# Third attention of a decoder layer: scores computed twice, the second time with keys on partitions, in place of turned probabilities

### What is the reference?

```python
x = _layernorm(x + _L0_attn_ref(x, ...))              # self-attention over 16 heads of 16 channels
x = _layernorm(x + _L0_xattn_ref(ctx_1024, ctx_1024, x, ...))   # cross-attention, one head
x = _layernorm(x + _L0_ffn_ref(x, ...))               # third attention, then a mixture of 8 experts, top 2
...
# in _L0_ffn_ref: 16 heads of 16 channels
h = rmsnorm(X, norm1_w)
q = (h @ wq).reshape(B, S, N_HEADS, D_HEAD)
k = (h @ wk).reshape(B, S, N_HEADS, D_HEAD)
v = (h @ wv).reshape(B, S, N_HEADS, D_HEAD)
scores = jnp.einsum('bshd,bthd->bhst', q, k) * scale
attn = jax.nn.softmax(scores, axis=-1)
ctx = jnp.einsum('bhst,bthd->bshd', attn, v).reshape(B, S, d)
X = X + ctx @ wo
```

### What does the change do?

The queries are projected once (`q3`, 256 wide) and not twice with zeros between the heads; ScalarE copies them from PSUM twice, each time with a mask that zeroes every second head (`q3_0e`, `q3_1e`). The keys are copied twice too, with the mask and with 1/16 in the 16 rows of the other head (`k3_0e`, `k3_1e`). `s3` and the maxima (`max3`) stay; the negated maxima are spread by two copies into `neg_max3`, 16 times for each head. `tm` turns them, and `qs` adds them to the queries, into the rows of the other head. `s3t` then makes the scores again with keys on partitions, less the maximum, and `exp3` takes the exponential from PSUM directly. `sub3`, `t3` and `t3e` are gone. The order and lags of all jobs of `phase_a`, their banks and some numbers of buffers are new, and loads with several buffers have a semaphore for each.

```diff
-BUFS = {"ctx_t": 2, "x_res": 2, "x1": 1, "vo": 1, "x2": 3, "v3": 1}
+BUFS = {"ctx_t": 2, "x_res": 1, "x1": 1, "vo": 1, "x2": 5, "v3": 2}
...
+    "s3_0": (0, 1, 2, 3), "tm_0": (6,), "s3t_0": (0, 1, 2, 3), "pv3_0": (7,), "s3_1": (0, 1, 2, 3),
+    "tm_1": (4,), "s3t_1": (0, 1, 2, 3), "pv3_1": (4,), "out3": (6,), "turn_h2": (7,), "logits": (5,),
...
+    "pe": [("vo", 3), ("o1_0", 2), ("s3_0", 4), ("qx", 3), ("o1_1", 2), ("to1_0", 2), ("sx", 3), ("tm_0", 4),
+        ("s3_1", 4), ("turn_h2", 6), ("to1_1", 2), ("turn_px", 3), ("v3", 4), ("pvx", 3), ("qk1_0", 0),
+        ("s3t_0", 4), ("tm_1", 4), ("out1", 2), ("qk1_1", 0), ("s1_0", 1), ("logits", 6), ("s3t_1", 4),
+        ("out3", 5), ("s1_1", 1), ("pv3_0", 4), ("v1", 0), ("turn_h", 3), ("pv3_1", 4), ("t1_0", 1),
+        ("turn_x1", 2), ("t1_1", 1), ("q3", 3), ("k3", 3)],
...
-                    elif job in ("q3_0", "q3_1", "k3"):
+                    elif job in ("q3", "k3"):
                         after(pe, "h_lo", pair)
-                        mm = to_rows(dst, "w" + job[:2], 2 * int(job[3]) if job[0] == "q" else 0, "h")
+                        mm = to_rows(dst, "w" + job, 0, "h")
...
-                    elif job.startswith("t3_"):
-                        a, i = int(job[3]), int(job[4])
-                        after(pe, f"exp3_{a}{i // 2}", pair)
-                        for h in range(4):
-                            mm = pe.transpose(dst[:, h * S:(h + 1) * S], p3[:, a, 4 * i + h, :], ident[:, :])
+                    elif job in ("tm_0", "tm_1"):
+                        a = int(job[3])
+                        after(pe, f"max3_{a}", pair)
+                        for m in range(NG):
+                            mm = pe.transpose(dst[:, m * S:(m + 1) * S], neg_max3[:, a, m, :], ident[:, :])
+                    elif job in ("s3t_0", "s3t_1"):
+                        a = int(job[4])
+                        after(pe, f"qs_{a}", pair)
+                        after(pe, "k3_1e", pair)
+                        for m in range(NG):
+                            for j in range(HG):
+                                rows = slice(32 * j, 32 * (j + 1))
+                                mm = pe.matmul(dst[:, 512 * j + m * S:512 * j + (m + 1) * S], k3[rows, m, a * S:(a + 1) * S],
+                                               qs[rows, a, m, :], start=True, stop=True)
...
+                        act.activation(p3t[:, a, 4 * j:4 * j + 4, :],
+                                       bank[f"s3t_{a}"][:, 512 * j:512 * (j + 1)].rearrange("p (h n) -> p h n", h=4), ACT.Exp)\
+                           .then_inc(done[job], 1)
...
-                    elif job.startswith("sub3_"):
-                        a, i = int(job[5]), int(job[6])
-                        after(dve, f"max3_{a}", pair)
-                        free(dve, f"t3_{a}{2 * i}", pair)
-                        free(dve, f"t3_{a}{2 * i + 1}", pair)
-                        heads = slice(8 * i, 8 * i + 8)
-                        dve.tensor_tensor(p3[:, a, heads, :], bank[f"s3_{a}"].rearrange("p (h n) -> p h n", h=H)[:, heads, :],
-                                          max3[:, a, heads].unsqueeze(2).to_broadcast([P, 8, S]), ALU.subtract).then_inc(done[job], 1)
+                    elif job in ("qs_0", "qs_1"):
+                        a = int(job[3])
+                        after(dve, f"tm_{a}", pair)
+                        after(dve, "q3_1e", pair)
+                        free(dve, f"s3t_{a}", pair)
+                        dve.tensor_tensor(qs[:, a, :, :], bank[f"tm_{a}"].rearrange("p (m n) -> p m n", m=NG),
+                                          q3[:, :, a * S:(a + 1) * S], ALU.add).then_inc(done[job], 1)
```

More of the change, by code:

```diff
@@ L57 @@
 SCHEDULE = {
[6 rows of a table removed]
-    "act": [("o3_hi", 5), ("sq_h", 3), ("exp3_10", 4), ("norm_h", 3), ("h_hi", 3), ("ctx_hi", 1), ("exp3_11", 4),
[9 rows of a table removed]
[L74 to L77, removed]
[8 rows of a table added]
+        ("x_hi", 0), ("qxe", 3), ("o1hi_0", 2), ("expx", 3), ("h2e", 6), ("pxe", 3), ("o1hi_1", 2),
[7 rows of a table added]
+        ("root_h2", 7), ("sum", 7), ("x_lo", 1), ("ctx_lo", 3)],
+    "sp": [("load_ctx", 3), ("store_v1", 2), ("store_sum", 7), ("load_k1", 2), ("load_q1", 2), ("load_v1", 2),
+        ("store_q1", 1), ("load_x", 0), ("load_res", 2), ("store_h2", 6), ("store_l", 7)],
 }
 BANK = {
[6 rows of a table removed]
[5 rows of a table added]
 }
-BUFS = {"ctx_t": 2, "x_res": 2, "x1": 1, "vo": 1, "x2": 3, "v3": 1}
+BUFS = {"ctx_t": 2, "x_res": 1, "x1": 1, "vo": 1, "x2": 5, "v3": 2}
 JOBS = [job for steps in SCHEDULE.values() for job, _ in steps]
@@ L104 @@
     *((f"qk1_0{e}", f"qk1_1{e}") for e in ("", "e")),
-    *((f"q3_0{e}", f"k3{e}", f"q3_1{e}") for e in ("", "e")),
+    ("q3", "k3"), ("q3_0e", "q3_1e", "k3_0e", "k3_1e"),
     *((f"{n}_0", f"{n}_1") for n in ("s1", "max1", "sub1", "exp1", "den1", "t1", "t1e", "o1", "o1e", "to1", "o1hi", "o1lo",
-                                   "s3", "max3", "pv3", "o3e")),
-    *(tuple(f"{n}_{a}{i}" for a in range(2) for i in range(2)) for n in ("sub3", "exp3")),
-    *(tuple(f"{n}_{a}{i}" for a in range(2) for i in range(4)) for n in ("t3", "t3e")),
+                                   "s3", "max3", "tm", "qs", "s3t", "pv3", "o3e")),
+    tuple(f"exp3_{a}{i}" for a in range(2) for i in range(4)),
 ]
 FAMILY = {job: (job,) for job in JOBS} | {job: family for family in FAMILIES for job in family}
+RINGS = {"load_ctx": "ctx_t", "load_res": "x_res"}
 FILLS = ("load_x", "load_ctx", "load_res")
@@ L157, in phase_a @@
         router = sb("router", [P, DK, E])
-        QW = NG * P
-        widths = {"wqk1": 2 * D, "wv1": D, "wo1": D, "wq3": QW, "wk3": D, "wv3": D, "wo3": D}
+        head_mask = sb("head_mask", [P, 4])
+        widths = {"wqk1": 2 * D, "wv1": D, "wo1": D, "wq3": D, "wk3": D, "wv3": D, "wo3": D}
         scales = {"wq3": DH ** -0.5}
@@ L190, in phase_a @@
         q3 = sb("q3", [P, NG, TOK])
-        k3 = sb("k3", [P, DK, TOK])
+        k3 = sb("k3", [P, NG, TOK])
+        neg_max3 = sb("neg_max3", [P, 2, NG, P])
+        qs = sb("qs", [P, 2, NG, S])
         v3 = sb("v3", [P, BUFS["v3"], 2 * H, 2 * DH])
@@ L195, in phase_a @@
         max3 = sb("max3", [P, 2, H])
-        p3 = sb("p3", [P, 2, H, S])
         p3t = sb("p3t", [P, 2, H, S])
@@ L209, in phase_a, with by_dk @@
         squares = {n: sb(f"squares_{n}", [P, 2]) for n in ("h", "h2")}
[L212 to L217, removed]
+        def by_dk(b):
+            return b.rearrange("p (d n) -> p d n", d=DK)
+        raw = {"wqk1": by_dk(qs[:, :, :, :].rearrange("p a m n -> p (a m n)")), "wv1": o3[:, :, :], "wo1": rden3[:, :, :],
+               "wq3": x3[:, :, :], "wk3": by_dk(p3t[:, 0, 12:16, :].rearrange("p h n -> p (h n)")),
+               "wv3": by_dk(p3t[:, 1, 8:12, :].rearrange("p h n -> p (h n)")),
+               "wo3": by_dk(p3t[:, 1, 12:16, :].rearrange("p h n -> p (h n)"))}
         factor = {n: p3t[:, i // 2, 4 * (i % 2):4 * (i % 2) + 4, :].rearrange("p h n -> p (h n)").rearrange("p (d n) -> p d n", d=DK)
@@ L224, in phase_a @@
         bank = {job: psum[:, 512 * min(b):512 * min(b) + 512 * len(b)] for job, b in BANK.items()}
-        counters = {family: sem(f"{family[0]}_done") for family in sorted(set(FAMILY.values()))}
-        done = {job: counters[FAMILY[job]] for job in JOBS}
+        counters = {family: sem(f"{family[0]}_done") for family in sorted(set(FAMILY.values())) if family[0] not in RINGS}
+        done = {job: counters[FAMILY[job]] for job in JOBS if job not in RINGS}
+        loaded = {job: [sem(f"{job}_{i}") for i in range(BUFS[b])] for job, b in RINGS.items()}
         const_loaded, factor_loaded = sem("const_loaded"), sem("factor_loaded")
@@ L230, in phase_a @@
         raw_hi_done, raw_lo_done = sem("raw_hi_done"), sem("raw_lo_done")
-        factors_ready, product_hi_done, product_lo_done, product_bias_done = (
-            sem(n) for n in ("factors_ready", "product_hi_done", "product_lo_done", "product_bias_done"))
-        zeros_set, ones_set, power_set, slots_filled = sem("zeros_set"), sem("ones_set"), sem("power_set"), sem("slots_filled")
+        factors_ready, product_hi_done, product_done = (sem(n) for n in ("factors_ready", "product_hi_done", "product_done"))
+        zeros_set, ones_set, slots_filled = sem("zeros_set"), sem("ones_set"), sem("slots_filled")
         eps_done, half_step_done = sem("eps_done"), sem("half_step_done")
@@ L238, in phase_a @@
         raw_loaded.update(zip(split_order, ((first_loaded, 16), (second_loaded, 16))))
-        CONSTS = 8
+        CONSTS = 9
         def steps(engine, step):
@@ L247, in after @@
             family = FAMILY[job]
+            if job in loaded:
+                copies = len(loaded[job])
+                engine.wait_ge(loaded[job][pair % copies], 16 * (pair // copies + 1))
+                return
             engine.wait_ge(done[job], (family.index(job) + 1 + len(family) * pair) * 16 * DMAS[job] if job in DMAS else
@@ L273, in rest @@
```

(123 more changed lines are left out.)

### What did one profiled run look like?

The page is one execution under the profiler, slowest core; times in us unless marked ns, Lnnn a source line. Parts: engine busy times, 40 slices in busy tenths (PEclk is TensorE's granted clock), DMA queues, the critical chain, the costliest instruction groups (busy, mean ns, idle before and its releaser), DMA issues. The chain is left out here.

```text
span 1249.2 us, 32134 instructions
## 1 busy us (share of the span) xinstructions
PE 1112.2 (89%) x12564; PEld 1048.3 (84%) x12564; DVE 846.7 (68%) x1351; ACT 669.9 (54%) x1312; POOL 586.5 (47%) x630
## 2 busy tenths in 40 slices
PE   4789999999999999999863879799999999999981
PEld 3678998898888898999753878699999999999981
DVE  2558887787787787778654533367767777676666
ACT  2236565556565656666652322256666666666544
POOL 3333442333432433433210367446776777676555
PEclk9899999999999999999985889799999999999995
DMA  7655554443554443440017522246666676667264
GB/s 221 128 103 103 104 112 99 99 111 64 110 120 95 103 103 55 85 95 19 19 36 269 221 86 92 86 149 239 210 230 237 226 247 221 240 216 238 88 206 168
DMA packets 288309, 176.58 MB, mean 141 GB/s; under 512 B 212976, under 2 KB 256752, under 8 KB 287536
## 3 DMA queue, kind: packets, MB, share of 16 engines
q1 hardware_dynamic: 277456, 148.90, 43.2%
q0 software_dynamic: 6816, 18.69, 4.2%
q10 hardware_dynamic: 3888, 6.95, 1.5%
HBM read 130.51 MB, written 54.28 MB: 148 GB/s over the span
## 5 line engine op out<-in xcount | busy, mean ns | idle before, releaser
L1365 DVE TENSOR_TENSOR prod<-silu,up 128x512 f32<-128x512 f32 x110 | 75.2, 684 | 162.9 <-ACT silu L1219 129.0
L1349 DVE TENSOR_TENSOR we_lo<-w_raw,we_hi 128x1024 fp32r<-128x1024 f32 x117 | 147.7, 1304 | 13.8 <-ACT we_hi L1203 10.8
L1486 POOL TENSOR_TENSOR act_lo<-prod,act_hi 128x512 fp32r<-128x512 f32 x78 | 100.6, 1289 | 99.9 <-ACT act_hi L1226 99.9
L1494 POOL DMA_INDIRECT routed_scratch<-y_rows,slot_place x78 | 134.8, 1728 | 21.2 <-issue 14.5
L1219 ACT ACTIVATE silu<-gate 128x512 f32<-128x512 f32 x110 | 64.9, 590 | 130.5 <-PE up L1150 101.7
L1203 ACT ACTIVATE we_hi<-w_raw 128x1024 fp32r<-128x1024 f32 x117 | 118.0, 1049 | 18.9 <-DMA w_raw<-in_w_down 18.5
L1226 ACT ACTIVATE act_hi<-prod 128x512 fp32r<-128x512 f32 x110 | 69.6, 632 | 89.9 <-DVE prod L1365 86.4
L873 POOL TENSOR_SCALAR var_eps_z<-mean_var_z 128x2 f32<-128x2 f32 x16 | 3.1, 192 | 238.4 <-DVE mean_var_z L726 238.4
L552 ACT ACTIVATE p3t<-psum 128x512 f32<-128x512 f32 x128 | 73.8, 597 | 42.4 <-PE psum L502 42.2
L1453 POOL DMA_INDIRECT slots_scratch<-h_rows,slot_index x64 | 65.8, 1028 | 52.1 <-PE up L1150 33.1
L818 DVE TENSOR_REDUCE max<-psum 128x16 f32<-128x2048 f32 x32 | 73.2, 2286 | 11.6 <-PE psum L495 11.5
(11 more groups left out here) (259 smaller groups left out, 3405.5 us busy)
## 6 DMA issues: line engine op xcount, KB each, us to landing
w_raw<-in_w_gate SPq DMA_DIRECT2D x40, 512.0 KB
w_raw<-in_w_up SPq DMA_DIRECT2D x40, 512.0 KB
w_raw<-in_w_down SPq DMA_DIRECT2D x40, 512.0 KB
slots_scratch<-in_empty SPq DMA_DIRECT2D x39, 258.0 KB, 3.8
slot_rows<-slots_scratch SPq DMA_DIRECT2D x39, 258.0 KB
w_raw<-routed_scratch SPq DMA_DIRECT2D x32, 256.0 KB, 3.9
x_t<-in_x_t SPq DMA_DIRECT2D x16, 256.0 KB, 4.5
x_res<-in_x SPq DMA_DIRECT2D x16, 256.0 KB, 3.1
```

The lines of the kernel that those rows point to most:

```text
L1349: dve.tensor_tensor(w_lo[:, kind, :], w_raw[:, use % 2, kind, :], w_hi[:, kind, :].bitcast(F32), ALU.subtract).then_inc(w_lo_done, 1)
L1365: dve.tensor_tensor(prod[:, h, :], silu[:, h, :], up[h][:, :], ALU.mult).then_inc(prod_done, 1)
L1486: pool.tensor_tensor(act_lo[:, n % 2, h * FH:(h + 1) * FH, :], prod[:, h, :].rearrange("p (f n) -> p f n", f=FH), act_hi[:, n % 2, h * FH: ...
L1494: pool.indirect_dma_start(out=scratch["routed"], out_offset=bass.IndirectOffsetOnAxis(ap=slot_place[:, i % METAS, j:j + 1], axis=0), in_=y ...
```

### How long did it take before?

| what | before |
|---|---|
| time, median of 3 runs | 1254.48 us (1249.11 to 1257.69) |
| time of the profiled execution | 1250.98 us |
| its span | 1249.2 us |
| PE busy | 1112.2 us, 89% |
| PEld busy | 1048.3 us, 84% |
| DVE busy | 846.7 us, 68% |
| ACT busy | 669.9 us, 54% |
| POOL busy | 586.5 us, 47% |
| instructions | 32134 |
| mean DMA rate | 141 GB/s |

### What happened to the run time?

Run time went down by 3.1%.

| kernel | median | ratio to before (95%) |
|---|---|---|
| before | 1255.28 us (1249.11 to 1257.69, 4 runs) | |
| after | 1211.91 us (1205.89 to 1220.63, 4 runs) | 0.9689 (0.9657 to 0.9721) |

The change makes the kernel 43 us faster. Where that comes from is read first from TensorE, split at the end of its last first-phase product. The windows view of before, TensorE alone; columns: length, PE busy (instructions), clock, DMA share, rate.

A forecast was written before the change was run, and what follows sets the result against it. TensorE was taken to bound the first phase: 28 us less work plus 10 us less idle time sum to 38 us, with the second phase unchanged. Forecast 1216 us, range 1190 to 1246.

The forecast's parts named there:

- TensorE sets the pace: First phase: TensorE is the limit, busy 57.09 of 60 us in a settled stretch, VectorE 47.49, ScalarE 33.41.
- The work removed: First phase, TensorE: net 1.7 us less work for each pair of sequences, 28 us over 16 pairs.
- The projection: TensorE, first phase: dropping the second query projection, 12 matmuls, saves 1.54 us for each pair.
- The 32 turns: TensorE, first phase: the turns of probabilities go, 3.2 us for each pair, at 0.79 us for 8.
- The eight turns of the maxima: TensorE, first phase: new work added by the change, 0.8 us for each pair.
- Idle time was to fall by 10 us: TensorE, first phase: a third of its idle time was counted on to go, 10 us.
- The 29 us: TensorE's idle time before: 2.91 of 60 us, taken as 1.8 us of each pair over the pairs.
- fewer short hand-overs from ScalarE: First phase: reason given, together with a new order, for TensorE's idle time falling by 10 us.
- 3 us of new work for each pair: VectorE, first phase: four small copies and two half-width additions replace four subtractions of 1.217 us each.
- it moves further from the limit: First phase: VectorE trades subtractions for cheaper work and ScalarE drops eight copies, so both move further from the limit.
- The second phase was to stay: Second of the kernel's two phases: forecast to stay as it is, with no gain or loss.
- The rival: First phase: TensorE stands through both maximum reductions, 2.286 us each; 46 us more, 1300 us; slower by over 1%: chance 0.08.

### Why was the prediction right?

The main cause is that TensorE, which sets the pace of the first phase, has 31.3 us less work in it (600.28 to 568.98 us busy), and that in the new order this work comes off the time: its idle time fell too, from 60.4 to 48.6 us. Most of that work is the second query projection: done again in the kernel after, it added 25.5 us of work and took the time from 1211.91 to 1234.59 us. The new order is part of the cause: taking the same projection out in the old order gave only 4 us, and with the projection done twice the kernel after is still 17 us faster than before. The second product of scores, which the change is named for, is worth little by itself on TensorE: with turns put back there the kernel took 1216.57 us.

Point by point:

- That TensorE sets the pace, and the work on it is what counts: right for the kernel after. It is busy for 60.00 of 60 us in a settled stretch, and 25.5 us more of work cost 22.7 us.
- The work removed, forecast at 28 us net, measured 31.3 us. The projection was put at 1.54 us for each pair and measured 25.5/16, 1.6 us. The 32 turns were priced from one group of eight, 0.79 us, at 3.2 us; all the groups of a pair in the trace before add up to 3.6 us. The eight turns of the maxima were put at 0.8 us and took 0.95 us.
- That this work comes off the time one for one was taken for granted, and it does not hold in the old order. With the queries projected once and nothing else changed, the kernel of before took 1247.5 us against 1251.5 us: work went, but idle time rose from 60.4 to 76.3 us. Of the new waits 10.2 us, in 14 waits, were for a PSUM bank that VectorE was still reading; the second projection had hidden that chain. The sum came out because the change brought a new order along with it.
- Idle time was to fall by 10 us, a third of 29 us, and fell by 11.8 us. The number came out by luck. The 29 us were 2.91 us of one 60 us window, carried over to 16 pairs; that window held a wait of 2.45 us, the longest of the settled ones. Those waits were eight, 10.1 us in all, and not a third but all of them went. The reason given, fewer short hand-overs from ScalarE, missed the cause. They came from one job of ScalarE that stood up to 5.40 us for a store (33.7 us in eight pairs), with two copies behind it that TensorE needed. Moving that one job in the kernel of before brought 11 us (1240.1 us) with the old computation; in the kernel after, ScalarE no longer waits for that store in the settled stretch.
- VectorE was to get 3 us of new work for each pair and got 2.3 us. That it moves further from the limit holds for its work, 29.2 to 26.9 us for each pair, but not for its share of the time, which stays at 0.78 because the pairs come faster. ScalarE's share fell from 0.59 to 0.56. The second phase was to stay, and its 2.9 us more are within what kernels with the same second phase show.
- The rival, that the longer chain on four shared banks makes TensorE stand through the maximum reductions, did not come true: the new order puts other work between its links, and no wait shows in the settled stretch.

The Trainium skill, "TensorEngine Tiling (Array Packing)", Performance Considerations, says that a product over at most 32 rows can be packed four times on the array. The trace agrees in direction: a score product of 32 instructions over 32 rows takes 1.11 us, 35 ns each, where a turn over 128 rows of as many columns takes about 100 ns (0.79 us for eight). So the second product of 16 heads together with the turns of the maxima, 1.5 to 1.65 us, costs about as much as turning 16 heads, 1.66 us.

The Trainium skill, "Perfetto Trace Analysis", Optimization Strategy, says that the same gap coming back on the engine that should be saturated can mean that room in SBUF or PSUM is short. That was so here: with the queries projected once and the ScalarE job moved, a gap of 0.70 us came back with each pair. Giving one job another PSUM bank took that wait away, and the median went from 1233.5 to 1227.9 us, with single runs that overlap.

The old scheme with turned probabilities gets more than half of the way in nearly the old order: with the queries projected once, the one ScalarE job moved and one bank changed, the kernel took 1227.9 us, 16 us above after. In the profiles TensorE is busy 6.6 us longer there than in the kernel after (575.56 against 568.98 us) and idle 12.7 us longer (61.3 against 48.6 us), and 8.4 us of that idle time lies in the first 200 us, in which the pipeline fills. Whether the new order or the lighter load of VectorE and ScalarE made that difference stays open: the new order with the whole old computation was not tried.

### What carries over to other kernels?

On the engine that sets the pace, price each instruction that goes and comes from start to start in the timeline, and then ask what ran in its shadow: here the same 12 matmuls for each pair were worth 4 us (2 to 9) in one order and 22.7 us in another. When work is taken out, look at what the next job in the list waits for, a bank above all. And a single job that waits for a store, in an engine's strict list, can hold up another engine by way of the jobs behind it; moving it is a cheap test, and here it gave 11 us. Last, count idle time over whole rounds of the work: one window of 60 us suggested 29 us where 10.1 us stood.

### What did the runs show of the hardware?

- Going over to a product on a part of the array seems to cost something: in a pair of the kernel after, four turns held TensorE for 0.35 to 0.49 us where a product over 128 rows and 128 columns followed, for 0.54 us where a score product over 32 rows followed, and for 0.53 us where a product of 32 columns (`pv3`) followed. The Trainium skill, "TensorEngine Tiling (Array Packing)", Key Properties, says that a change of tiling mode drains the engine; these times point the same way, but no run isolates it.
- In the run with turns in place of the second product, 16 turns took 1.66 us from start to start in the settled stretch and 3.30 us near the end of the first phase, where a pause of 1.93 us had come shortly before. The granted clock was 1.00 up to 514 us, then came the pause, and from 518 to 522 us it was 0.50, the lower of the two levels of 1.2 and 2.4 GHz; from 524 us on it was 1.00 again. So this pause cost more than its own length. In the kernel after, a pause of 1.33 us at 512.5 us left the clock at 1.00.
